# Graph attention layer: left score products of groups 1 to 3 two pairs later in VectorE's order

**Trace summary.** One profiled execution on the slowest core, in us unless ns is written; L12 is line 12 of the kernel. 1 busy time (PEld: TensorE's weight loads), 2 busy tenths in 40 slices (PEclk: granted clock), 3 DMA queues, 4 the chain that ended last, 5 costly groups with the idle time before them and its releaser, 6 DMA issues.

```text
span 218.0 us, 3496 instructions
## 1 busy us (share of the span) xinstructions
PE 202.5 (93%) x1166; PEld 165.0 (76%) x1166; DVE 160.2 (73%) x396; ACT 145.9 (67%) x262; POOL 52.2 (24%) x77
## 2 busy tenths in 40 slices
PE   6699799999999999999999899999999899999950
PEld 3577588787878888888787688887797788887850
DVE  2649999867696776777766787777766787958672
ACT  2397769687866858577953859578953849484453
POOL 3511111111002423231112323231122323222141
PEclk9999999999999999999999999999999999999995
DMA  5989999999816979495515969745008264555102
GB/s 167 295 301 372 344 278 295 311 311 296 234 51 204 281 145 283 95 270 124 184 36 214 270 145 255 157 97 99 0 29 277 44 119 88 107 114 96 48 0 96
DMA packets 19827, 38.89 MB, mean 178 GB/s; under 512 B 2017, under 2 KB 8033, under 8 KB 19810
## 3 DMA queue, kind: packets, MB, share of 16 engines
q0 software_dynamic: 4608, 16.78, 35.3%
q1 hardware_dynamic: 15202, 21.90, 29.5%
HBM read 19.80 MB, written 2.10 MB: 100 GB/s over the span
## 4 chain that ended last, share of the span: by engine, by line
PE 41%; DVE 26%; issue 15%; ACT 15%; POOL 1%; DMA 1%; POOLq 0%; DVEq 0%; ACTq 0%
PE acc L352 11%; PE acc L368 10%; DVE e_t L642 7%; ACT a_t L479 5%; PE acc L376 5%; PE post_bank L396 5%; ACT aq_t L487 4%; PE tp_bank L337 3%; DVE early L625 3%; DVE e_lo L650 3%; ACT e_hi L494 2%; DVE t_lo L667 2%; DVE gate_products L694 2%; DVE den_parts L656 2%; DVE x_parts L673 1%
## 5 line engine op out<-in xcount | busy, mean ns | idle before, releaser
L352 PE MATMUL acc<-a_t,x_parts 128*128 128x512 f32 x256 | 64.9, 395 | 3.1 <-ACT a_t L479 3.0
L368 PE MATMUL acc<-e_hi,x_parts 128*128 128x512 f32 x256 | 66.6, 402 | 0.0
L642 DVE SCALAR_TENSOR_TENSOR e_t<-w_row,p_col,aq_t 128x512 f32<-128x512 f32 x64 | 45.2, 747 | 22.0 <-ACT aq_t L487 20.3
L352 PEld LDWEIGHTS acc<-a_t,x_parts 128*128 128x128 f32 x256 | 46.8, 189 | 14.3 <-ACT a_t L479 2.0
L368 PEld LDWEIGHTS acc<-e_hi,x_parts 128*128 128x128 f32 x256 | 45.8, 188 | 8.4
L494 ACT ACTIVATE e_hi<-e_t 128x1024 fp32r<-128x1024 f32 x32 | 34.0, 1063 | 22.4 <-DVE e_t L642 21.8
L650 DVE TENSOR_TENSOR e_lo<-e_t,e_hi 128x1024 fp32r<-128x1024 f32 x32 | 39.1, 1221 | 9.2 <-ACT e_hi L494 9.0
L487 ACT ACTIVATE aq_t<-tp_bank,q_col 128x512 f32<-128x512 bf16 x64 | 40.8, 699 | 0.1
L479 ACT ACTIVATE a_t<-tp_bank 128x512 fp32r<-128x512 bf16 x64 | 34.6, 595 | 3.0 <-PE tp_bank L337 2.5
L376 PE MATMUL acc<-e_lo,x_parts 128*128 128x512 f32 x128 | 34.5, 391 | 0.0
L892 POOL DMA_DIRECT2D den_parts<-e_t x24 | 20.9, 870 | 36.4 <-DVE e_t L642 25.1
(11 more groups left out here) (92 smaller groups left out, 179.4 us busy)
## 6 DMA issues: line engine op xcount, KB each, us to landing
den_parts<-e_t POOLq DMA_DIRECT2D x32, 512.0 KB, 5.1
raw<-in_adj_dram SPq DMA_DIRECT2D x15, 1024.0 KB, 11.1
x_sb<-in_x_dram SPq DMA_DIRECT2D x4, 512.0 KB, 9.7
out_dram<-y_out SPq DMA_DIRECT2D x12, 128.0 KB, 1.7
raw<-in_adj_dram SPq DMA_DIRECT2D x2, 512.0 KB, 7.6
out_dram<-raw SPq DMA_DIRECT2D x4, 128.0 KB, 1.7
w_raw<-in_L_gnn_W_sa_dram SPq DMA_DIRECT2D x1, 256.0 KB, 2.8
w_raw<-in_L_gnn_W_gcnb_dram SPq DMA_DIRECT2D x1, 256.0 KB, 10.4
```

The source lines that it names most:

```text
L352: mm = nc.tensor.matmul(acc[A0 + h][:, :], x_parts[:, part, t, h * P:(h + 1) * P], a_t[:, u % A_SLOTS, :], start=(t == 0 and part == HI), ...
L368: nc.tensor.matmul(acc[E0 + h][:, :], x_parts[:, part, t, h * P:(h + 1) * P], e_hi[:, k % E_PAIRS, i, :], start=(t == 0 and part == HI), s ...
L642: nc.vector.scalar_tensor_tensor(out=e_t[:, k % E_PAIRS, i, :], in0=w_row[:, c, :], scalar=p_col[:, u % T:u % T + 1], in1=aq_t[:, u % AQ_S ...
```

**Starting point.**

| what | value |
|---|---|
| time, median of 3 (lowest, highest) | 220.06 us (219.11, 220.08) |
| time of the profiled execution | 219.87 us |
| span of the profiled execution | 218.0 us |
| PE busy | 202.5 us (93%) |
| DVE busy | 160.2 us (73%) |
| ACT busy | 145.9 us (67%) |
| chain that ended last, by engine | PE 41%; DVE 26%; issue 15%; ACT 15% |

**Reference program.**

```python
type_sum = adj @ x
attn_a = sigmoid(concat([type_sum, x], 1) @ Wa.T + ba)
attn_b = sigmoid(concat([type_sum, x], 1) @ Wb.T + bb)
h = x @ W_sa
s_left, s_right = h @ a_sa[0, :256], h @ a_sa[0, 256:]
e = where(adj != 0, exp(-leaky_relu(s_left[:, None] + s_right[None, :], 0.01)), 0)
x_a = (e / (sum(e, 1) + 1e-5)) @ h
x_b = adj @ (x @ W_gcnb) + b_gcnb
out = layernorm(x + sigmoid(attn_a * x_a + attn_b * x_b))
```

**Change tried.** In chunk 0 the left products of groups 1, 2 and 3 move in VectorE's list from pairs 1, 3 and 5 to pairs 3, 5 and 7. TensorE's spreads of them move from after pairs 2, 4 and 6 to after pairs 3, 5 and 7. ScalarE's exponentials of groups 1 and 2 move from pairs 5 and 7 to pairs 6 and 8, and that of group 3, with `u_col`, from after pair 8 to after pair 9. The small remainder of the bias (`low_bias`) moves on VectorE from pair 4 to pair 6. No instruction is added or taken away.

```diff
@@ TensorE
                 sum_e_high(k)
                 sum_e_low(k)
-                if k in (2, 4, 6):
+                if k in (3, 5, 7):
                     spread_s_left(k // 2)
@@ ScalarE
-                if k in (5, 7):
-                    row_of_w((k - 3) // 2)
+                if k in (6, 8):
+                    row_of_w(k // 2 - 2)
                 high_e(k)
                 if k == 0:
                     high_x(GROUP, GROUP)
                 if k == 5:
                     high_w()
-                if k == CPAIRS:
+                if k == CPAIRS + 1:
                     row_of_w(3)
                     act.wait_ge(dots_ready[0], T)
                     nc.scalar.activation(u_col[:, :], s_col[:, 0, :], ACT.Exp, scale=-SLOPE).then_inc(u_col_ready, 1)
@@ VectorE
                 if k in (0, 2, 4):
                     low_x(k // 2 + 1)
                     dots(1, k // 2 + 1)
-                if k in (1, 3, 5):
-                    dots(0, k // 2 + 1)
-                if k == 4:
+                if k in (3, 5, 7):
+                    dots(0, k // 2)
+                if k == 6:
                     low_bias()
```

**Effect.** The kernel now needs 0.6% less time.

The changed kernel takes 218.49 us (median of 6 runs, 218.40 to 218.83) against 220.07 us (median of 6, 219.11 to 220.27): ratio 0.994, 95% interval 0.9925 to 0.9955. That is 1.58 us less. The span of the profiled execution goes from 218.0 to 216.6 us, with the same 3496 instructions.

A forecast was written before the change was run, and what follows sets the result against it. The prediction took TensorE as fed nearly without a gap in chunk 0, but for a 1.61 us wait caused by VectorE's lateness. It summed 220.06 - 1.6 = 218.4 us, range 217.5 to 219.6 us.

The forecast's parts named there:

- The cause: Before pair 3 in chunk 0: moving group 1's products shrinks TensorE's wait for `a_t` from 1.61 us to about 0.1 us.
- The sum: Whole kernel: 220.06 - 1.6 = 218.4 us, with the later chunks shifting as a whole.
- VectorE one block ahead until pair 7: Chunk 0, VectorE: the block of about 1.5 us taken out of pair 1 stays a lead until pair 7.
- About 0.4 us lost in pair 7: VectorE, pair 7: the last block lands in 1.13 us of idle before `e_lo`, losing about 0.4 us of lead.
- The exponential of group 3 gives it back: ScalarE: this exponential (0.58 us) no longer stands ahead of pair 9's copy, which returns the about 0.4 us lost.
- `den_sum` 1.5 us earlier: End of chunk 0: `den_sum`, for which TensorE waits 0.28 us at 65.25 us, comes some 1.5 us earlier.
- The way to the other side: Before the first projection: waiting for `den_sum` or `w_row` loses the 1.5 us and some 0.5 us more, for 220.6 us.

**Why the prediction was right.**

It forecast 218.4 us and faster; 218.49 us was measured.

**The cause.** In the kernel before, TensorE waited 1.61 us before the sums of pair 3, for an adjacency copy that ScalarE could not begin because the rounding of pair 2's edge weights stood ahead of it and waited 1.50 us for VectorE, which was still at the left products of group 1. With the blocks moved, that sum begins at 24.91 instead of 26.38 us, 1.47 us earlier; late in the kernel, at 168 us, TensorE is still 1.49 us ahead, and the time fell by 1.58 us: the gain is the wait, and it is kept. With the left products of groups 1 to 3 left out of the changed kernel, 4.4 us less work for VectorE, the time was 218.04 us, only 0.45 us less, so after the change TensorE is fed in chunk 0.

The Trainium skill, "PSUM — Partial Sum Buffer", section "Engine vs sequencer instructions", states that the queues of ScalarE and VectorE are strict first in, first out. The trace agrees: the copy stayed behind the rounding through its idle 1.50 us, and came 1.47 us earlier (24.19 instead of 25.66 us) once VectorE's block was out of the way.

**The sum: right, with some luck in the last tenth.** The prediction's working leaves about 0.1 us of the wait, so 1.5 us of gain and some 218.6 us; its sum takes off 1.6 us, which makes 218.46 and was written 218.4. The lead at pair 3 measured 1.47 us, and the two profiled executions differ by as much (219.87 and 218.40 us). The medians differ by 1.58 us, while single executions of one kernel spread over 1.16 us before and 0.43 us after.

**VectorE one block ahead until pair 7: right, and the later blocks are a condition of the gain.** With the first block moved into pair 3, its spread with it, and everything else left where it was, pair 3 began just as early, but TensorE waited 0.97 us before pair 6 and the time was 219.76 us, 0.15% less than before instead of 0.6%. VectorE was busy for 25.2 of the 26 us from 16 to 42 us before the change; the block taken out of one pair there and put into another came due again before the stretch ended. Ahead of pair 6 the changed kernel has moved two things more, the block of group 2 and the small bias remainder. Of these the block is needed by estimate, since the remainder gave VectorE only 0.57 us of lead, less than the wait of 0.97 us. That group 3's block had to move too is not shown: VectorE is idle for 1.35 us in pair 6 of the changed kernel, where the block of about 1.55 us would nearly have fitted.

**About 0.4 us lost in pair 7: right in size, incomplete in its path.** VectorE's lead was 1.82 us at the edge weights of pair 7 (49.10 to 47.28 us) and 1.47 us at the remainder after the block, so 0.35 us went. The prediction did not see two things. The lead had grown first, from 1.26 to 1.83 us within pair 4: the small bias remainder left pair 4 and went into idle time in pair 6. And the block reaches TensorE by another way than `e_lo` of pair 7: ScalarE's copy of chunk 0's sums waits for all left products (0.35 us), VectorE's remainder of those sums stands behind the block, and TensorE needs that before pair 8. With group 3's block alone moved, its spread and its exponential with it, there was no lead; TensorE waited 0.62 us there and the kernel was 0.2% slower, 220.44 us. With the whole change the price is about 0.26 us, the start of pair 8 with and without the products (52.13 and 51.87 us).

**The exponential of group 3 gives it back: so it did, but the time does not need it.** In the changed kernel TensorE's lead was down to 1.04 us at its last product before the step that needs the denominators, `den_sum` (64.69 to 63.65 us). That step then followed 0.12 us later instead of 0.56 us, which gave back 0.44 us. With VectorE's order alone changed, and every spread and exponential left in place, the copy for pair 9 began 0.52 us later than in the changed kernel and TensorE waited 0.37 us for `den_sum`. But there it had kept its lead until that wait (63.19 us, 1.50 us early), since its spread of group 3's products still stood before pair 8 and filled the wait there, and the kernel took 218.59 us, the same within the intervals (0.9923 to 0.9953 and 0.9925 to 0.9955). So in the whole change the later exponential paid for the later spread, and no more.

**`den_sum` 1.5 us earlier: right.** The step began at 63.77 instead of 65.25 us, and its wait of 0.28 us went. That is in the sum, not on top of it: it made up for what TensorE had lost since pair 7.

**The way to the other side** (at the end of chunk 0 the new places cost more than the lead, through the wait for `den_sum` or `w_row`, 220.6 us) did not come. With group 3's block alone moved the kernel was nearly as slow, 220.44 us, but by another wait: the one for `den_sum` went there too, and the loss lay before pair 8, at the remainder of chunk 0's sums.

The share of TensorE in the chain that ended last rose from 41% to 64% with the change, but it was 38% with VectorE's order alone, at the same time within 0.1 us. In that last kernel the chain leaves TensorE at the wait of 0.37 us for `den_sum` and goes back over VectorE and ScalarE; in the changed kernel, without that wait, it stays on TensorE from 14 to 70 us. Here the share tells which engine came last, by a few tenths of a microsecond, and not how much time hangs on it.

**What to carry to other kernels.**

When a fed engine waits, follow the wait back through the in-order lists: here TensorE's 1.61 us led over a copy on ScalarE, held up in its list by another pair's rounding, to products on VectorE that nobody needed yet. Ask of deferred work whether it passes the stretch in which its engine has no idle time: moved by a step within it, the first block brought 0.15%, and much of the wait came back later (0.97 of 1.61 us). Going further has a price too: the last block's place cost 0.26 us here, and no run shows that it had to go so far. Look at the new place for what stands behind it in the same list and who waits for that, since the first consumer hit may be another than the one next to it.
